# Eight-core attention and gated feed-forward kernel: norm steps spread over jobs, transfers by need, borders between stages rearranged

### Which function is being tuned?

```python
xn = layernorm(x)                              # no scale, no bias
q_c  = rms_norm(xn @ wq_down.T, q_norm_w)      # 1536
kv_c = rms_norm(xn @ wkv_down.T, kv_norm_w)    # 512
q_nope, q_pe = q_c @ wq_up.T, rope(q_c @ wq_rope.T)        # 16 heads of 128 and 64
k_nope, v = split(kv_c @ wkv_up.T)                         # 16 heads of 128 and 128
k_rope = rope(xn @ wk_rope.T)                              # shared by the heads
probs = softmax(causal([q_nope, q_pe] @ [k_nope, k_rope].T / sqrt(192)))
s = (probs @ v) @ wo.T
g = (xn @ gate_w.T) * gate_s                   # 5632
u = (xn @ up_w.T) * up_s
out = x + s * silu(((silu(g) * u) @ down_w.T) * down_s)
```

### What was edited?

- First stage: ScalarE's root (LS), VectorE's factors (L2) and ScalarE's scaling (X) of a tile's norm become events of their own; L1, L2 and X stand one job apart. The steps of the key norm (kc, kd, ka) start one job later for the first tile of a pair and one for the second, and within one job's events have an order of their own. The x tiles get a fifth buffer (three in rotation where there were two). The 12 blocks of the query weight are loaded singly, three after each x tile of the second group of rows.
- First border: three of the four rope weights (1 to 3) are loaded during heads 1 to 3, and cosines and sines in three parts each.
- Second border: the first block of rows for the gate and up products (2 MB) is loaded during head 13 of the second stage, the other three in 12 parts, one for each of the first attention units; the scales are loaded in the first stage. TensorE waits only for what it reads.
- Third border: the last four sums are made by GpSimd in the fourth stage, and the first two blocks for P1 are loaded before the border. The tiles lie elsewhere to make this possible.
- Fourth stage: the attention rows come in half blocks, into four buffers of 512 KB where there were two of 1 MB, and TensorE takes a pair of row tiles' first eight heads and then its last eight. The column scales are loaded after the third group of P1.

```diff
+        with ExitStack() as tctx:
+            xb = [right(tctx, f"xb{i}", [128, D], F32) for i in range(3)]
+        with ExitStack() as tctx:
+            wqr_early = [right(tctx, f"wqr{i}", [128, NRQ * 256], BF16) for i in range(3)]
+            wup0 = right(tctx, "wup0", [128, 20 * 128], BF16)
+        with ExitStack() as tctx:
+            xc0 = right(tctx, "xc0", [128, NDC * 512], BF16)
+        dctx = gctx.enter_context(ExitStack())
+        b22_early = [weight_piece(dctx, "b22", k) for k in range(3)]
...
-                    after[j + 4].append(("kc", n))
-                    after[j + 5].append(("kd", n))
-                    after[j + 6].append(("ka", n))
-                    after[j + 13].append(("kc", n + 1))
-                    after[j + 14].append(("kd", n + 1))
-                    after[j + 15].append(("ka", n + 1))
+                    for m, k in ((n, 5), (n + 1, 14)):
+                        after[j + k].append(("kc", m))
+                        after[j + k + 1] += [("ks", m), ("kd", m)]
+                        after[j + k + 2].append(("ka", m))
                     after[j + per + 1].append(("qc", n))
-                    after[j + per + 2].append(("qd", n))
+                    after[j + per + 2] += [("qs", n), ("qd", n)]
                     after[j].append(("xs", n))
+                first = [("L1", 0, 0), ("LS", 0, 0), ("L1", 0, 1), ("LS", 0, 1), ("L2", 0, 0), ("X", 0, 0), ("L1", 0, 2),
+                         ("LS", 0, 2), ("L2", 0, 1), ("X", 0, 1), ("tn", 0, 0), ("L1", 0, 3), ("LS", 0, 3), ("L2", 0, 2),
+                         ("X", 0, 2), ("tn", 0, 1), ("L2", 0, 3), ("X", 0, 3), ("tn", 0, 2), ("tn", 0, 3)]
+                for n in range(0, 8, 2):
+                    j = n // 2 * per
                     for i, k in enumerate(TURN_JOBS):
                         m, t = n + 1 + i // 4, i % 4
                         if m < 8:
                             turn_of[j + k] = (m, t)
+                            after[max(-1, j + k - 2)].append(("X", m, t))
+                            after[max(-1, j + k - 3)] += [("LS", m, t), ("L2", m, t)]
                             after[max(-1, j + k - 4)].append(("L1", m, t))
-                            after[max(-1, j + k - 3)].append(("L2", m, t))
-                ev = [("L1", 0, 0), ("L2", 0, 0), ("L1", 0, 1), ("L2", 0, 1), ("L1", 0, 2), ("L2", 0, 2), ("tn", 0, 0),
-                      ("L1", 0, 3), ("L2", 0, 3), ("tn", 0, 1), ("tn", 0, 2), ("tn", 0, 3)]
-                ev += after[-1]
+                order = ("kc", "ks", "kd", "ka", "qc", "qs", "qd", "xs", "LS", "L2", "X", "L1")
+                for j in range(len(jobs)):
+                    after[j].sort(key=lambda e: order.index(e[0]))
...
+            XBUF = {k: (0, 1, 3, 4, 2)[i] if i < 5 else (i + 1) % 3 for i, k in enumerate(TILES)}
+            LOADED = {k: sum(XBUF[o] == XBUF[k] for o in TILES[:i + 1]) for i, k in enumerate(TILES)}
             PAST = {k: max([i + 1 for i, o in enumerate(TILES[:XN[k] - 1]) if BUF[o] == BUF[k]], default=0) for k in TILES}
-            NEXT = {TILES[PAST[k] - 1]: k for k in TILES if PAST[k] > 0}
+            NEXT = {max((o for o in TILES[:i] if XBUF[o] == XBUF[k]), key=TILES.index): k
+                    for i, k in enumerate(TILES) if LOADED[k] > 1}
...
+                arrived = lambda k: g.wait_ge(x_in[XBUF[k]], 16 * LOADED[k])
+                arrived((0, 2))
                 for z in range(4):
                     e.dma_start(out=wkvd[:, z * H:(z + 1) * H], in_=wkvd_d[:, z * H:(z + 1) * H]).then_inc(kvw_in[z], 16)
-                g.wait_ge(x_in[3], 16)
                 e.dma_start(out=wkr[:], in_=wkr_d).then_inc(krw_in, 16)
-                H = 3 * D
-                for z in range(4):
-                    if z >= 2:
+                arrived((1, 0))
+                for r in range(NRQ):
+                    if r == 3:
+                        arrived((1, 1))
+                    elif r == 6:
+                        arrived((1, 2))
                         g.wait_ge(turn_mm, 8)
-                    e.dma_start(out=wqd[z][:], in_=wqd_d[:, z * H:(z + 1) * H]).then_inc(qw_in[z], 16)
+                    elif r == 9:
+                        arrived((1, 3))
+                    e.dma_start(out=wqd[r // 3][:, (r % 3) * D:(r % 3 + 1) * D],
+                                in_=wqd_d[:, r * D:(r + 1) * D]).then_inc(qw_in[r // 3], 16)
...
-                    if ev_[0] == "L1":
+                    if ev_[0] == "LS":
                         _, n, t = ev_
                         sl = t % 2
                         g.wait_ge(var_inv, XN[n, t])
                         e.activation(ln[sl][:, 2:3], ln[sl][:, 1:2], AF.Sqrt).then_inc(ln_root, 1)
-                    elif ev_[0] == "L2":
+                    elif ev_[0] == "X":
                         _, n, t = ev_
-                        sl, i = t % 2, BUF[n, t]
+                        sl = t % 2
                         g.wait_ge(turn_mm, 2 * PAST[n, t])
                         g.wait_ge(ln_set, XN[n, t])
...
-                for hg in range(1, 4):
-                    e.dma_start(out=wqr[hg][:], in_=wqr_d[hg * 128:(hg + 1) * 128, :]).then_inc(wqr_in[hg], 16)
...
+                    if 1 <= h < 4:
+                        e.dma_start(out=wqr[h][:], in_=wqr_d[h * 128:(h + 1) * 128, :]).then_inc(wqr_in[h], 16)
                     if h == NH - 3:
+                        g.wait_ge(rot_mm, 24)
+                        load_xc(e, 0)
...
-                e.dma_start(out=cq[:], in_=csq_d[0:128, :]).then_inc(csq_in, 16)
-                e.dma_start(out=sn[:], in_=csq_d[128:256, :]).then_inc(csq_in, 16)
+                f = slice(0, 512)
+                for z in range(2):
+                    e.dma_start(out=(cq, sn)[z][:, f], in_=csq_d[z * 128:(z + 1) * 128, f]).then_inc(csq_in[0], 16)
+                for f in (slice(512, 1024), slice(1024, 2048)):
+                    for z in range(2):
+                        e.dma_start(out=(cq, sn)[z][:, f], in_=csq_d[z * 128:(z + 1) * 128, f]).then_inc(csq_in[1], 16)
...
-                            if u % 8 == 7:
+                            if u % 8 == 7 and u < NGU - 1:
...
+                g.wait_ge(h_set, NGU - 4)
+                g.wait_ge(h_out[A11], 16 * 4)
+                for n in range(2):
+                    e.dma_start(out=(gw0, uw0)[n][:], in_=hscr[A11 * 128:(A11 + 1) * 128, n * 2048:(n + 1) * 2048]).then_inc(
+                        ar_in[n], 16)
...
-                e.wait_ge(stage_done, 2 * ENGINES)
+                g.wait_ge(act_copy, NPC * NH // 2)
+                g.wait_ge(dve_copy, NPC * NH // 2)
+                g.wait_ge(rot_set, 4 * NH)
...
-                for c in range(4):
-                    e.dma_start(out=xc[c][:], in_=xnscr[c * 128:(c + 1) * 128, :]).then_inc(xc_in[c], 16)
-                g.wait_ge(gc_set, 2)
+                xc_parts = collections.deque((c, z) for c in range(1, 4) for z in range(4))
                 for ev_ in EVC:
+                    if ev_[0] == "S" and xc_parts:
+                        load_xc_part(e, *xc_parts.popleft())
...
-            b12, b22 = (piece(n, range(NPI)) for n in ("b12", "b22"))
-            NA = 5
-            ar = [sb(f"ar{i}", [128, 2048], BF16) for i in range(NA)]
-            oc = [sb(f"oc{i}", [128, NH * 256], BF16) for i in range(2)]
+            b12 = piece("b12", [0]) + b12 + piece("b12", [3])
+            b22 = b22_early + piece("b22", [3])
+            ar = [gw0, uw0] + [sb(f"ar{i}", [128, 2048], BF16) for i in range(2, NA)]
+            oc = [sb(f"oc{i}", [128, NH * 128], BF16) for i in range(4)]
...
-                            n = OC[p, name, pr]
                             pair = (4 if name[1] == "2" else 0) + pr
-                            if n >= 2:
-                                op, ow, opr = OCS[n - 2]
-                                g.wait_ge(bank_mm, BANK[op, ow, 2 * opr + 1])
-                            e.dma_start(out=oc[n % 2][:], in_=oscr[pair * 128:(pair + 1) * 128, :]).then_inc(
-                                oc_in[n % 2], 16)
+                            for z in range(2):
+                                n = OC[p, name, pr, z]
+                                if n >= 4:
+                                    op, ow, opr, _ = OCS[n - 4]
+                                    if z == 0:
+                                        g.wait_ge(oc_used, (n - 4) // 2 + 1)
+                                    else:
+                                        g.wait_ge(bank_mm, BANK[op, ow, 2 * opr + 1])
+                                e.dma_start(out=oc[n % 4][:], in_=oscr[pair * 128:(pair + 1) * 128,
+                                                                       z * 2048:(z + 1) * 2048]).then_inc(oc_in[n % 4], 16)
...
                 load_piece(e, b11, b11_in[3], 0, 0, 3)
+                for k in range(4):
+                    put_sum(e, g, NHC - 1, k)
                 for z in range(4):
                     used(g, 0, "P1", 1 + z)
                     load_wo(0, z)
```

(94 more changed lines are left out.)

156 lines of the change are left out of this document (64 added, 92 removed).

### Where does the old version spend its time?

The page is one execution under the profiler, slowest core; times in us unless marked ns, Lnnn a source line. Parts: engine busy times, 40 slices in busy tenths (PEclk is TensorE's granted clock), DMA queues, the critical chain, the costliest instruction groups (busy, mean ns, idle before and its releaser), DMA issues.

```text
span 3989.8 us, 63686 instructions; the slowest of 8 cores (3944.3 to 3989.8 us)
## 1 busy us (share of the span) xinstructions
PE 3661.7 (92%) x22288; PEld 1902.0 (48%) x22288; DVE 1876.0 (47%) x3608; ACT 1189.9 (30%) x1584; POOL 1055.8 (26%) x1525
## 2 busy tenths in 40 slices
PE   5888889999599999999999999999999679889999
PEld 2444445565355555555555555555554234334443
DVE  4554422232366656566665665665665032233233
ACT  3333211111244444444443444444443000000000
POOL 1221210002234444344444444344432100000000
PEclk8998978999799999999999999999999889999999
DMA  9332264555889998899999999999898866986566
GB/s 228 104 108 82 75 157 106 125 127 140 195 130 145 154 143 139 136 147 152 150 134 151 155 144 143 135 153 147 145 149 120 194 185 176 231 240 198 172 205 191
DMA packets 794774, 609.50 MB, mean 153 GB/s; under 512 B 639328, under 2 KB 692832, under 8 KB 784480
## 3 DMA queue, kind: packets, MB, share of 16 engines
q1 hardware_dynamic: 671728, 316.43, 40.4%
q0 software_dynamic: 96816, 208.21, 28.8%
q10 hardware_dynamic: 25920, 80.80, 6.9%
HBM read 429.61 MB, written 124.78 MB: 139 GB/s over the span
## 4 chain that ended last, share of the span: by engine, by line
PE 77%; DMA 11%; DVE 4%; ACT 3%; issue 2%; SPq 1%; POOL 0%; ACTq 0%; DVEq 0%; POOLq 0%
PE ps_u L1149 14%; PE ps_g L1149 14%; PE bk L1426 11%; PE ps_s L1114 6%; PE ps_o L1134 5%; PE ps_s L1117 5%; DMA pt<-pp 4%; PE ps_p L794 4%; PE bk L1441 4%; PE ps_p L806 3%; PE ps_p L799 3%; PE ps_mm L428 3%; DMA ar<-hscr 2%; DMA oc<-oscr 2%; PE ps_r L778 2%
## 5 line engine op out<-in xcount | busy, mean ns | idle before, releaser
L1232 ACT ACTIVATE pp<-ps_s,bia,scq 128x1024 bf16<-128x1024 f32 (+3 forms) x640 | 688.0, 1076 | 1039.9 <-DVE bia L1178 550.5
L1172 DVE TENSOR_REDUCE nmx<-ps_s 128x1 f32<-128x1024 f32 (+3 forms) x640 | 678.4, 1060 | 563.0 <-PE ps_s L1117 339.4
L1149 PE MATMUL ps_g<-xc,gw 128*128 128x512 bf16 x2816 | 640.1, 380 | 0.0
L1149 PE MATMUL ps_u<-xc,uw 128*128 128x512 bf16 x2816 | 638.8, 380 | 0.0
L1114 PE MATMUL ps_s<-hd 128*128 128x512 bf16 (+3 forms) x1280 | 343.8, 350 | 89.5 <-ACT pp L1232 84.3
L1426 PE MATMUL bk<-b,ar 128*128 128x512 bf16 x1760 | 386.0, 382 | 36.0 <-DMA ar<-hscr 35.0
L1149 PEld LDWEIGHTS ps_g<-xc,gw 128*128 128x128 bf16 x2816 | 269.3, 98 | 293.9 <-issue 5.1
L1149 PEld LDWEIGHTS ps_u<-xc,uw 128*128 128x128 bf16 x2816 | 268.8, 98 | 293.0 <-issue 3.5
L1062 POOL TENSOR_SCALAR ost<-oacc,linv 128x128 bf16<-128x128 f32 x256 | 154.7, 604 | 864.8 <-DVE linv L1195 861.4
L1134 PE MATMUL ps_o<-hd,pt 128*128 128x129 bf16 x4352 | 359.3, 221 | 4.2 <-DMA pt<-pp 2.8
L1117 PE MATMUL ps_s<-kro,hd 128*128 128x512 bf16 (+3 forms) x1280 | 345.8, 352 | 0.0
(11 more groups left out here) (143 smaller groups left out, 3903.1 us busy)
## 6 DMA issues: line engine op xcount, KB each, us to landing
ar<-hscr SPq DMA_DIRECT2D x154, 512.0 KB, 5.4
xb<-xk ACTq DMA_DIRECT2D x32, 1024.0 KB, 6.2
oc<-oscr SPq DMA_DIRECT2D x32, 1024.0 KB, 9.8
hscr<-hst POOLq DMA_DIRECT2D x110, 256.0 KB, 3.8
gw<-gateP POOLq DMA_DIRECT2D x176, 128.0 KB, 6.3
uw<-upP POOLq DMA_DIRECT2D x176, 128.0 KB, 7.0
vscr<-stv SPq DMA_DIRECT2D x64, 264.0 KB, 3.1
hd<-vscr POOLq DMA_DIRECT2D x128, 132.0 KB, 5.5
```

What stands on the lines that cost most here:

```text
L1149: mm = e.matmul(bk[:], W[:, dc * 128:(dc + 1) * 128], xc[hf][:, dc * 512:(dc + 1) * 512], start=(dc == 0), stop=(dc == NDC - 1))
L1172: e.tensor_reduce(nmx[n % 8][:], r3(ps_s[n % 2][:], 2)[:, :, 0:w], AX.XY, ALU.max, negate=True)._wait_ge(sc_done, n + 1).then_inc(max_set, 1)
L1232: e.activation(r3(pp[n % NP][:, 0:2 * w], 2), r3(ps_s[n % 2][:], 2)[:, :, 0:w], AF.Exp, bias=bia[n % 8][:], scale=scq[:, i:i + 1])._wait_g ...
```

### What were the times without the change?

| | us |
|---|---|
| timed, median of 3 | 4115.28 (4069.19 to 4396.66) |
| the profiled execution's own time | 3991.36 |
| its span, slowest core (core 1) | 3989.8 |
| spans of the 8 cores | 3944.3 to 3989.8 |
| mean granted TensorE clock, by core | 0.959 to 0.965 |
| PE, DVE, ACT, POOL busy on core 1 | 3661.7, 1876.0, 1189.9, 1055.8 |

### Did it help?

Faster: a run takes 2.5% less time than it did.

The ratio of the changed kernel's time to that of the kernel before is 0.975 (95% interval 0.970 to 0.980). The medians were 3890.27 us (4 runs, 3869.11 to 4212.97) and, with one more run of it on the same chip, 4092.23 us for the kernel before (4 runs, 3981.67 to 4396.66). In later comparisons the median of the kernel before was 3979.63 and 3978.18 us, so the ratio is the measure of the change, not the distance from 4115.28 us.

The account below looks back on a forecast made before the run. TensorE was taken to bound the kernel, busy 3661.7 of 3989.8 us. Holes removed, 40 + 12 + 28 + 22 + 18 = 120 us, some given back, made 108 us off the median: 4007 us, range 3945 to 4080.

Parts of the forecast that it names:

- First stage 40 us, most of it from the key norm's later place: First stage, TensorE idle 106 us: later key norm takes most of 29 + 22 us, separate norm steps half of 22; 40 us.
- The earlier x tiles and weights give some of the rest: First stage: earlier x tiles take some of the remaining idle time, but the weights' bytes still bound the first 100 us.
- The clock in a dense first stage may be granted lower than 0.92: First stage: some of the gain is given back, as a dense stage may get a clock below 0.92.
- First border 12 us: First border, 14 of 49 us idle: 12 us come back with 4.5 MB of rope weights and part of the cosines gone.
- Second border 28 us: Second border, 41 of 58 us idle: only the round from scores to probabilities, about 12 us, stays; 28 us gained.
- Third border 22 us: Third border, one 30 us wait for the first block: with it loaded and the sums behind the border, 22 us go.
- Fourth stage 18 us: Fourth stage: half blocks free their buffers sooner, taking 18 of 44 us of waits for attention rows.
- The whole: Whole kernel: 108 us off the median, giving 4007 us; chance 0.70 for faster by over 2%.
- The feared way to the slower side, to 4125 us: Denser TensorE's clock falls 3% and turned probabilities queue behind twelve parts of rows: near 4125 us; chance of slower 0.03.

### Why the size was right and the reasons were partly wrong

**The main cause.** The change makes the kernel 2.5% faster mostly because the steps of a tile's layer norm are separated: that part alone brings 1.5%. VectorE makes the statistics (L1), ScalarE the root, VectorE the factors (L2), ScalarE the scaled tile. Before the change the root stood in L1's job and the scaling in L2's, so each engine stood still for the other, and behind them stood the squares and bank releases that TensorE needed. The separation alone, put into the kernel before, shortened the first stage from 495 to 432 us and the kernel to 0.985 of its time (0.981 to 0.989), some 58 of about 99 us. Taken out of the changed kernel alone, it moved the end of that stage from 427 back to 493 us.

One such standstill in the trace of the kernel before, core 5 (start, duration, engine, line, what; idle time before it and what ended it). VectorE first, then ScalarE, then TensorE:

```profile
131.22 0.75 DVE L502 TENSOR_SCALAR qraw<-ps_mm,qnw_s 128x512 bf16<-128x512 f32 x1 [0.94 <-ACT sq L607]
131.88 0.68 DVE L538 COPY rb<-ps_mm 128x512 f32<-128x512 f32 x1
132.67 2.73 DVE L544 SCALAR_TENSOR_TENSOR kvst<-ps_kv,kvnw_s,rb 128x512 bf16<-128x512 f32 x4
...
136.16 0.16 DVE L492 SCALAR_TENSOR_TENSOR ln<-mv,ln 128x1 f32<-128x1 f32 x1
141.55 0.75 DVE L502 TENSOR_SCALAR qraw<-ps_mm,qnw_s 128x512 bf16<-128x512 f32 x1 [5.24 <-ACT sq L607]
```

```profile
136.41 2.09 ACT L577 ACTIVATE xn<-xb,ln 128x2048 bf16<-128x2048 f32 x1 [5.30 <-DVE ln L492]
...
139.02 1.94 ACT L592 ACTIVATE xt<-ps_t 128x1024 bf16<-128x1024 bf16 x2 [0.51 <-ACT xn L577]
140.84 0.61 ACT L607 ACTIVATE sq<-ps_mm 128x512 f32<-128x512 f32 x1
```

```profile
134.22 3.62 PE L428 MATMUL ps_mm<-xt,wqd 128*128 128x512 bf16 x16
142.45 3.33 PE L428 MATMUL ps_mm<-xt,wqd 128*128 128x512 bf16 x8 [4.61 <-DVE qraw L502]
...
146.06 1.89 PE L428 MATMUL ps_mm<-xt,wqd 128*128 128x512 bf16 x8
```

ScalarE stands for 5.30 us in front of the scaling (L577), since VectorE first releases a bank and stores the keys (L502 to L544) and only then makes the factors (L492). Then ScalarE scales and copies, and only at 140.84 does it square. VectorE waits 5.24 us for that square, and TensorE 4.61 us for the bank that VectorE then releases. The trace names the last link, a query bank (qraw) or a key sum (acck); the cause is three links back. The Trainium skill, "PSUM — Partial Sum Buffer", section "Engine vs sequencer instructions", says that ScalarE's and VectorE's queues are strict FIFO; by that rule an instruction that waits holds up all that stand behind it, and the trace agrees with its 5.30 us. ScalarE's waits for the norm (us in total, times, longest), core 5, in the kernel before (0 to 490 us) and in the changed one (0 to 425 us):

```profile
ACT ln L571 <- DVE ln L482: 79.1, 17, 11.6
ACT xn L577 <- DVE ln L492: 56.6, 28, 5.7
```

```profile
ACT ln L591 <- DVE ln L502: 21.2, 13, 3.6
ACT xn L597 <- DVE ln L512: 3.5, 4, 1.2
```

The other side of the exchange grew a little: VectorE's wait for the root (before L488, after L508) went from 19.1 to 30.7 us. With the steps joined again in the changed kernel ScalarE's waits are back (0 to 490 us), and with the steps separate in the kernel before they shrink (0 to 425 us):

```profile
ACT xn L596 <- DVE ln L511: 74.0, 26, 6.1
ACT ln L590 <- DVE ln L501: 73.5, 17, 8.0
```

```profile
ACT ln L575 <- DVE ln L486: 40.8, 16, 10.2
ACT xn L581 <- DVE ln L496: 13.1, 8, 2.9
```

**Step by step.**

- "First stage 40 us, most of it from the key norm's later place": wrong in size and in cause. It gave 68 us. The step that failed took the names in TensorE's waits (sums of squares 29, key factors 22, query bank 22 us) for separate causes and gave the last of them only half to the separate norm steps. The later key norm gains nothing: its sum, root and factors one job later, added alone to the kernel before, moved the stage's end from 495 to 505 us and the kernel to 1.003; undone alone in the changed kernel, the stage ended at 412 instead of 427 us.
- "The earlier x tiles and weights give some of the rest": right for the stage. With two x buffers in rotation and the query weight in four parts again it ended 14 us later; that kernel's one run took 3875.70 us, not more than the changed kernel's 3869.11 to 3894.06.
- "The clock in a dense first stage may be granted lower than 0.92": wrong in sign. With fewer holes it was 0.98, and 22 of the 68 us are that (the same products busy for 368 instead of 390 us). With the norm steps joined again it was 0.92, with them separate in the kernel before 0.98, and with the fewest holes (the key norm early in the changed kernel) 1.00, all on core 5. The rows above show how: after the 4.61 us hole eight products take 3.33 us from the first start to the last end, at a granted clock of 0.56 in this stretch, near the level of 1.2 GHz; eight a little later take 1.89 us at a granted clock of 1.00, the level of 2.4 GHz. The Trainium skill, "TensorE: Matmul & The Clock Gate", section "What's actually happening", says that the throttled clock is the default and that activity releases it; the trace agrees.
- "First border 12 us": about right. From the first rope product to the last product of the second stage, the kernel before with the key norm later and the one with the norm steps separate, which both keep the old border, took 494 us, and the changed kernel and its variants 484: 10 us. In the profile of the kernel before that stretch was 517 us, because six cores went through part of it at a clock of 0.81.
- "Second border 28 us": 16. The term assumed that only the round from scores to probabilities, 12 us, stays. ScalarE issues five parts of rows (2.5 MB) ahead of its first wait, and the first turned probabilities queue behind them: on core 5 they land 19.6 us after their issue. With the parts issued from the sixth attention unit on, they landed after 7.2 us and the border was 17 instead of 31.5 us long. But on core 5 11 of the 12 us gained there came back as waits in the next 76 us, and the third stage grew from 2028 to 2065 us: the kernel gained nothing.
- "Third border 22 us": 18. What is left there is one wait of 10 to 13 us, which GpSimd's report that it is done (L1137) ends; it stands behind GpSimd's waits for its transfers out. No part of this border was undone alone.
- "Fourth stage 18 us": missed. It went from 852 to 850 us. The changed kernel and its four variants, all with the half blocks, had 833 to 860 us, the kernel before and its two variants 850 to 852. On core 5 the wait for attention rows fell from 33.8 to 21.7 us, while that for blocks of the down product rose from 20 (47.7 less the 27.8 at the border) to 27 us, and that for VectorE's products with the column scales (L1515 before, L1576 after) and for those that finish an output tile (L1555 after) from 20.8 to 25.0 us together: the three nearly cancel. That the transfers only gave each other way is likely but was not tested.
- The whole: 108 us off 4115 were forecast, a ratio of 0.974; it is 0.975. The absolute time, 4007 us, was too high by 117, and 3890.27 lies below the range of 3945 to 4080 us: it was counted off the median of three runs of the kernel before (4069.19 to 4396.66 us), all longer than its profiled execution (3991.36) and its later medians (3979.63 and 3978.18). Taken as 0.975 of 4115 us the result is 4012 us, inside the range. The terms measured 68, 10, 16, 18 and 2 us, 114 in all, where 40, 12, 28, 22 and 18, 120 in all, were summed: a first stage 28 us better than forecast paid for what the second border and the fourth stage did not give. That the total fits is luck. The 2.5% are about 99 us; the third stage, which had no term and lasts 3 to 16 us longer, accounts for the rest as far as it is known.

The feared way to the slower side, to 4125 us, had two halves: a clock lower by 3%, and turned probabilities that queue behind the twelve parts of rows. The clock did not fall. The queue of probabilities behind the parts of rows is there, and makes the border about 14 us longer, but issuing the parts later did not make the kernel faster.

Open is why the third stage with the change lasts some 3 to 16 us longer (2027 to 2031 us in the changed kernel and the three variants that load the rows as it does, 2015 to 2024 in the kernel before and its two variants). The scatter of single cores in it, 26 us in the changed kernel's profile and up to 56 in another, is larger than that.

### What carries over to other kernels?

When two in-order engines pass small results to and fro, give each step a place of its own, one piece of main work after the step that feeds it, so that the result is there when the other engine comes to it. Don't judge such a change by the name that the bottleneck's wait bears: follow it back over the other engines' own waits, and look there for an instruction with much idle time before it and little work. Price a removed hole with the clock that returns after it: here holes of 47 us cost another 22 in slow products.

### What did the runs show of the hardware?

TensorE's granted clock was 0.81, between its two levels of 1.2 and 2.4 GHz, for over 100 us on end while the engine was fully busy (on core 1 of the kernel before from about 539 to 664 us). Core 1 and core 3 of the kernel before, the same stretch of the second stage (length, PE, PEld, DVE, ACT, POOL busy; clock, DMA share, GB/s):

```profile
540.00:600.00 60.00, 60.00 (x419) 34.47 (x417) 14.77 (x16) 8.19 (x8) 6.19 (x6) 0.81 0.39 95
```

```profile
540.00:600.00 60.00, 60.00 (x482) 35.49 (x480) 17.51 (x19) 10.24 (x10) 6.18 (x6) 1.00 0.41 122
```

From 560 to 640 us each product of 512 columns was recorded with 434 to 438 ns on core 1 and with 379 on core 3. In the profile of the kernel before six cores had it (0, 1 and 4 to 7), in that of the changed kernel two (2 and 3, with a mean of 0.84 from 458 to 620 us), and on the cores taken from the other profiles none had it in this stage. It costs such a core 23 to 25 us, and it was not tried what brings it. It falls on different cores from run to run, so a stage is best compared by the median of the cores.
